# Eight small tables instead of five fetched by matmul in two of four quarters, and dense rows in four row groups

### What is the reference?

```python
e = stack([tbl_f[ids[:, f]] for f in range(26)], axis=1)         # 512 x 26 x 32
x1 = einsum('bik,bjk,hij->bhk', e,  e, W1) + b1[None, :, None]   # 128 x 26 x 26
x2 = einsum('bik,bjk,hij->bhk', x1, e, W2) + b2[None, :, None]   # 128 x 128 x 26
z = concatenate([x1, x2], axis=1).sum(-1)                        # 512 x 256
h = concatenate([z, dense_ctx], axis=1)                          # 512 x 272
h = relu(h @ W_top1 + b_top1)                                    # 512
h = relu(h @ W_top2 + b_top2)                                    # 256
y = h @ W_top3
```

### What was edited?

Eight tables (13 to 17, 19 to 21) go by matmul in quarters 0 and 2, five in quarters 1 and 3; so 18 gathers in quarters 0 and 2, 21 in the others. The first quarter's ids are broadcast by matmul with the identity instead of a DMA, and ids and `w2` are loaded in more pieces. The dense products move behind the `v` products; the weights' and inputs' 16 dense rows stand at partitions 0, 32, 64 and 96, one group for each of the four products, and nothing is padded with zeros. Three of their four copies out of PSUM move from ScalarE to VectorE, ahead of `fold_v`. Sixteen idle products with the identity are added on TensorE.

```diff
-OF, NF, RP = 13, 5, 10
+OF, NF, RP = 13, 9, 10
+SMALL = list(ROWS)          # 13..17, 19, 20, 21
+NS, NSV = 5, 3
+NALL = NS + NSV
+WIDE = (0,2)
+WARM_LOADS, WARM_LISTS = 6, 10
-FETCH_AT, LAY_AT = 10, 18
+FETCH_AT, LAY_AT = 10, 17
...
+def marked(q):
+    return SMALL[:NALL if q in WIDE else NS]
+def until(q):
+    return sum(len(marked(r)) for r in range(q))
...
# candidates_of(q)
-                    pe.wait_ge(tables_in, 16 * NF)
-                    pe.wait_ge(d_out, M1)
+                    pe.wait_ge(tables_in, 16 * NALL)
...
+                if q in WIDE and q > 1:
+                    pe.wait_ge(z2_ready, q - 1)
+                    pe.wait_ge(z1_ready, q - 1)
-                for f in range(NF):
+                for j, f in enumerate(marked(q)):
...
# TensorE, before the v products
-            pe.wait_ge(dense_in, 32)
-            for m in range(M1):
-                nc.tensor.matmul(bank[4 + m][:, 0:(NQ - 1) * P], wt1_d[:, m * P:(m + 1) * P],
-                                 dense[:, 0:NQ - 1].rearrange("p q s -> p (q s)"), start=True, stop=True)
+            keep_warm(WARM_LOADS, 0)
+            pe.wait_ge(small_cast, 1)
+            for j, f in enumerate(marked(0)):
+                mm = nc.tensor.matmul(spread_ids(j), at(ident[0:NF], f - OF, (0, NA)), ids_small_f[:], start=True, stop=True)
...
# TensorE, after the v products
+            pe.wait_ge(masked_ready, NALL)
+            pe.wait_ge(dense_in, 32 * M1)
+            for m in range(M1):
+                nc.tensor.matmul(bank[4 + m][:, 0:(NQ - 1) * P], wt1_d[m * SQ:m * SQ + ND],
+                                 dense[m * SQ:m * SQ + ND, 0:NQ - 1].rearrange("p q s -> p (q s)"), start=True, stop=True)
+            keep_warm(WARM_LISTS, 3)
...
# mlp_first(q)
+                if q + 2 in WIDE:
+                    pe.wait_ge(masked_ready, until(q + 3))
...
# mlp_first_of_dense
-                    nc.tensor.matmul(h1_out(NQ - 1, m), wt1_d[:, m * P:(m + 1) * P], dense[:, NQ - 1, :], start=True, stop=False)
+                    nc.tensor.matmul(h1_out(NQ - 1, m), wt1_d[m * SQ:m * SQ + ND],
+                                     dense[m * SQ:m * SQ + ND, NQ - 1, :], start=True, stop=False)
...
# GpSimd
-            nc.gpsimd.memset(wt1_d[:], 0.0).then_inc(padded, 1)
-            nc.gpsimd.memset(dense[:], 0.0).then_inc(padded, 1)
...
# VectorE, after last_group(0)
+            for m in range(1, M1):
+                dve.wait_ge(d_filled, m + 1)
+                nc.vector.tensor_scalar(dense_h1[:, m, :], bank[4 + m][:, 0:(NQ - 1) * P], bt1[:, m:m + 1], None,
+                                        ALU.add).then_inc(d_out_late, 1)
             fold_v(False)
             fold_v(True)
```

More of the change, by code:

```diff
@@ L19 @@
 M1, M2 = N1 // P, N2 // P
-OF, NF, RP = 13, 5, 10
-ROWS = {13: 1250, 14: 1000, 15: 1000, 16: 1250, 17: 1000}
+OF, NF, RP = 13, 9, 10
+ROWS = {13: 1250, 14: 1000, 15: 1000, 16: 1250, 17: 1000, 19: 1250, 20: 1000, 21: 1250}
+SMALL = list(ROWS)
[3 more added lines that the diff above has]
+WARM_LOADS, WARM_LISTS = 6, 10
 NA = 125
-FETCH_AT, LAY_AT = 10, 18
+FETCH_AT, LAY_AT = 10, 17
 CLEAR = SQ * (F + 1) * NG // 2
@@ L38 @@
 ORDER = [f for c in range(3) for f in range(FIRST[c], FIRST[c] + N_OF[c])]
-assert sorted(ORDER) == list(range(F)) and FIRST[2] <= OF and OF + NF <= FIRST[2] + NA2
+assert sorted(ORDER) == list(range(F)) and all(FIRST[2] <= f < FIRST[2] + NA2 for f in SMALL[:NS])
+assert SMALL[:NS] == list(range(SMALL[0], SMALL[0] + NS)) and SMALL[NS:] == list(range(SMALL[NS], SMALL[NS] + NSV))
+assert FIRST[1] < SMALL[NS] and SMALL[-1] < FIRST[1] + NV
 LIST1 = [0, 36, 72]
@@ L52, with gathers @@
 NPART = 3
-def gathers(part):
-    return [f for f in (range(U0, NU), range(V0, NUV), range(A0, F))[part] if not OF <= ORDER[f] < OF + NF]
+def marked(q):
+    return SMALL[:NALL if q in WIDE else NS]
+def until(q):
+    return sum(len(marked(r)) for r in range(q))
+def gathers(q, part):
+    return [f for f in (range(U0, NU), range(V0, NUV), range(A0, F))[part] if ORDER[f] not in marked(q)]
 G1, G2 = 4, 8
@@ L92, in build @@
         emb = sb("emb", [P, NQ, F * K])
-        ids_row = sb("ids_row", [NA, NQ, NF * P], I32)
-        hot = ids_row[:].bitcast(F32)
+        early = sb("early", [P, B])
+        y_sb = early[0:1, :]
+        ids_small, ids_small_f = early[0:NF, 0:P].bitcast(I32), early[0:NF, P:2 * P]
+        low_f, quot, quot_big, quot_rp = (
+            early[:, 2 * P + i * NF * NQ:2 * P + (i + 1) * NF * NQ].rearrange("p (f q) -> p f q", f=NF) for i in range(4))
+        hot_first = sb("hot_first", [NA, NALL * P])
+        ids_row = [None, *(sb(f"ids_row{q}", [NA, len(marked(q)) * P], I32) for q in range(1, NQ))]
+        hot_of_quarter = [hot_first[:], *(r[:].bitcast(F32) for r in ids_row[1:])]
         marks_sb = sb("marks_sb", [P, 2 + RP])
         low_id = sb("low_id", [P, NF, NQ])
-        low_f, quot, quot_big, quot_rp = (sb(n, [P, NF, NQ]) for n in ("low_f", "quot", "quot_big", "quot_rp"))
         mask = sb("mask", [P, NF, NQ, RP])
-        table_sb = sb("table_sb", [NA, NF, RP * K])
+        table_sb = sb("table_sb", [NA, NALL, RP * K])
         emb_t = sb("emb_t", [P, 2, NSLOT, SQ])
         prod_0 = sb("prod_0", [P, SQ * NP])
-        v_or_prod_1 = sb("v_or_prod_1", [P, F * NCOL])
+        v_or_prod_1 = sb("v_or_prod_1", [P, max(F * NCOL, SQ * NP + NALL * RP * K)])
         vmat = v_or_prod_1[:]
@@ L112, in build @@
         w1_sb = sb("w1_sb", [P, F, F])
-        from_first = w1_sb[0:NA].rearrange("p a b -> p (a b)")[:, 0:NF * P]
         w1_pairs = sb("w1_pairs", [P, NCOL])
         wgt1 = sb("wgt1", [P, F + 1, P])
-        masked_0, masked_1, masked_2 = (a[:, o:o + NF * RP * K].rearrange("p (f b k) -> p f b k", f=NF, b=RP) for a, o in (
-            (wgt1[:].rearrange("p a c -> p (a c)"), 0), (emb_t[:].rearrange("p a f t -> p (a f t)"), 0), (v_or_prod_1, SQ * NP)))
+        masked_0, masked_1, masked_2 = (a[:, o:o + n * RP * K].rearrange("p (f b k) -> p f b k", f=n, b=RP) for a, o, n in (
+            (wgt1[:].rearrange("p a c -> p (a c)"), 0, NALL), (emb_t[:].rearrange("p a f t -> p (a f t)"), 0, NS),
+            (v_or_prod_1, SQ * NP, NALL)))
         masked_of = (masked_0, masked_1, masked_2, masked_2)
@@ L130, in build @@
         wt1 = sb("wt1", [P, 2, N1])
-        wt1_d = sb("wt1_d", [P, N1])
+        wt1_d = sb("wt1_d", [P, P])
         wt2 = sb("wt2", [P, M1, N2])
@@ L135, in build @@
         dense_h1 = sb("dense_h1", [P, M1, (NQ - 1) * P])
+        from_first = dense_h1[0:NA].rearrange("p m s -> p (m s)")[:, 0:NALL * P]
+        w1_flat = w1_sb[:].rearrange("p a b -> p (a b)")
         h1_sb = sb("h1_sb", [P, M1, P])
         h2_sb = sb("h2_sb", [P, M2, P])
-        y_sb = sb("y_sb", [1, B])
         bank = [ctx.enter_context(nc.psum_tensor(f"bank{i}", [P, 512], F32)) for i in range(8)]
@@ L145, in build @@
         z2_bank, z1_bank, h1_bank = bank[5:8]
-        ids_in = sem("ids_in")
+        ids_in = [sem(f"ids_in{i}") for i in range(2)]
+        small_in = sem("small_in")
+        small_cast = sem("small_cast")
+        spread = sem("spread")
         w1_in = sem("w1_in")
         cols_in = sem("cols_in")
-        w2_in = [sem(f"w2_in{i}") for i in range(2)]
+        w2_in = [sem(f"w2_in{c}") for c in range(3)]
         mlp_in = sem("mlp_in")
-        padded = sem("padded")
         dense_in = sem("dense_in")
@@ L155, in build @@
         d_out = sem("d_out")
+        d_out_late = sem("d_out_late")
         h1_summed = sem("h1_summed")
@@ L223, in build, with candidates @@
         GRAM_MOVES = 1 + NA2
-        def candidates(q, f):
-            return bank[f if q else 4 + f % 4][:, 0:RP * K]
+        def candidates(q, j):
+            if q == 0:
+                return bank[4 + j % 4][:, 0:RP * K]
+            return (bank[j] if j < NS else h1_bank)[:, 0:RP * K] if j <= NS else (z1_bank, z2_bank)[j - NS - 1][:, P:P + RP * K]
         def h1_out(q, m):
@@ L232, in h2_out, with spread_ids @@
             return bank[(4, 7)[m]][:, 0:P] if q == NQ - 1 else z1_bank[:, (1 + m) * P:(2 + m) * P]
+        def spread_ids(j):
+            return bank[4 + j // 4][0:NA, j % 4 * P:(j % 4 + 1) * P]
         y_out = z1_bank[0:1, 3 * P:4 * P]
@@ L237, in _ @@
         def _(sp):
-            sp.dma_start(idx[:], ids.rearrange("(q p) f -> p q f", p=P)).then_inc(ids_in, 16)
+            ids_q = ids.rearrange("(q p) f -> p q f", p=P)
+            sp.dma_start(idx[:, 0], ids_q[:, 0]).then_inc(ids_in[0], 16)
+            sp.dma_start(ids_small[:], ids_of[:, 0:P]).then_inc(small_in, 16)
             sp.dma_start(cols_sb[:], columns).then_inc(cols_in, 16)
             sp.dma_start(marks_sb[:], marks).then_inc(marks_in, 16)
[L241 to L247, removed]
-                    for f in range(NF):
-                        n = ROWS[OF + f] // RP
-                        sp.dma_start(table_sb[0:n, f], tables[OF + f].rearrange("(a b) k -> a (b k)", b=RP)).then_inc(tables_in, 16)
+            sp.dma_start(idx[:, 1:], ids_q[:, 1:]).then_inc(ids_in[1], 16)
```

(129 more changed lines are left out.)

### Where does the old version spend its time?

The page is one execution under the profiler, slowest core; times in us unless marked ns, Lnnn a source line. Parts: engine busy times, 40 slices in busy tenths (PEclk is TensorE's granted clock), DMA queues, the critical chain, the costliest instruction groups (busy, mean ns, idle before and its releaser), DMA issues.

```text
span 154.8 us, 5408 instructions
## 1 busy us (share of the span) xinstructions
PE 127.9 (83%) x2350; PEld 111.0 (72%) x2350; DVE 84.8 (55%) x264; ACT 85.1 (55%) x186; POOL 90.2 (58%) x92
## 2 busy tenths in 40 slices
PE   0069999760799597999999999998999299999993
PEld 0035666430798466997999897897989199989992
DVE  0533959799999288999950957861075602000000
ACT  4355737989345329595355877323667643460031
POOL 4777777777887877877777777777774000000000
PEclk9999999999579999999999999999999969999999
DMA  5965457811000510100111411001231000031000
GB/s 158 397 92 167 114 104 163 211 41 17 13 10 15 114 24 15 19 13 13 17 17 17 115 25 16 13 17 17 57 74 26 4 0 6 4 75 37 11 0 1
DMA packets 10175, 8.71 MB, mean 56 GB/s; under 512 B 3165, under 2 KB 8967, under 8 KB 10152
## 3 DMA queue, kind: packets, MB, share of 16 engines
q1 hardware_dynamic: 7032, 4.94, 12.9%
q0 software_dynamic: 2688, 1.38, 6.9%
q10 hardware_dynamic: 432, 2.05, 3.4%
HBM read 6.59 MB, written 0.00 MB: 43 GB/s over the span
## 4 chain that ended last, share of the span: by engine, by line
POOL 56%; PE 18%; issue 17%; DMA 4%; ACT 2%; POOLq 1%; DVE 1%
POOL emb L284 56%; PE bank L366 5%; PE bank L387 4%; DMA emb<-in_tbl,idx 2%; DMA idx<-in_ids 2%; PE bank L350 2%; ACT diag L527 1%; PE bank L434 1%; PE bank L442 1%; POOLq L84 1%; PE bank L390 1%; PE bank L411 1%; PE bank L427 1%; PE bank L424 1%; PE bank L419 1%
## 5 line engine op out<-in xcount | busy, mean ns | idle before, releaser
L284 POOL DMA_INDIRECT emb<-in_tbl,idx x84 | 88.6, 1055 | 27.3 <-issue 25.3
L480 ACT ACTIVATE sums<-bank 128x432 f32<-128x432 f32 x32 | 17.1, 533 | 25.0 <-PE bank L366 24.8
L387 PE MATMUL bank<-sums,wgt 128*128 128x128 f32 x208 | 24.3, 277 | 1.7 <-ACT sums L480 0.9
L387 PEld LDWEIGHTS bank<-sums,wgt 128*128 128x128 f32 x208 | 23.5, 192 | 2.8 <-ACT sums L480 1.8
L527 ACT ACTIVATE diag<-emb_t 32x256 f32<-32x256 f32 (+1 forms) x48 | 24.0, 500 | 0.4
L366 PE MATMUL bank<-diag,prod 128*32 128x108 f32 x512 | 17.2, 282 | 7.0 <-ACT diag L527 5.9
L366 PEld LDWEIGHTS bank<-diag,prod 128*32 128x32 f32 x512 | 14.3, 120 | 8.7 <-issue 8.4
L713 DVE STREAM_TRANSPOSE emb_t<-emb 128x256 f32<-128x256 f32 (+3 forms) x24 | 8.0, 370 | 19.4 <-DMA emb<-in_tbl,idx 19.4
L366 PE MATMUL bank<-diag,v_or_prod 128*32 128x108 f32 x512 | 16.2, 276 | 1.9 <-ACT diag L527 1.9
L324 PE MATMUL bank<-w_pairs,sums 128*128 128x352 f32 x52 | 15.9, 460 | 1.2 <-ACT v_or_prod L569 1.2
L672 DVE TENSOR_TENSOR v_or_prod<-v_or_prod 128x40 f32<-128x40 f32 (+18 forms) x71 | 16.6, 312 | 0.3
(11 more groups left out here) (89 smaller groups left out, 171.2 us busy)
## 6 DMA issues: line engine op xcount, KB each, us to landing
sums<-in_w_t ACTq DMA_DIRECT2D x2, 832.0 KB, 6.0
emb<-in_tbl,idx POOLq DMA_INDIRECT x84, 3.4
sums<-sums_raw SPq DMA_DIRECT2D x8, 160.0 KB
ids_row<-in_ids_of SPq DMA_DIRECT2D x4, 312.5 KB
wt<-in_W_top SPq DMA_DIRECT2D x2, 512.0 KB, 8.8
gram<-sums_raw SPq DMA_DIRECT2D x40, 8.0 KB
table_sb<-in_tbl SPq DMA_DIRECT2D x3, 125.0 KB
w_sb<-in_w ACTq DMA_DIRECT2D x1, 338.0 KB, 3.1
```

Of the source, the lines that this page charges most:

```text
L284: nc.gpsimd.indirect_dma_start(out=emb[:, q, f * K:(f + 1) * K], out_offset=None, in_=tables[ORDER[f]], in_offset=bass.IndirectOffsetOnAxi ...
L387: nc.tensor.matmul(z2_bank[:, 0:P], wgt1[:, l, :], sums1[:, l, :], start=(l == 0), stop=False)
L480: nc.scalar.activation(sums1[:, :, n * G1 * NG:(n + 1) * G1 * NG].rearrange("p l (t g) -> p l t g", g=NG), sum1_banks[n % 3][:, 0:G1 * W1] ...
```

### How long did it take before?

| what | value |
|---|---|
| median of 3 runs | 155.54 us (154.34 to 156.58) |
| profiled execution, own time | 156.63 us |
| its span in the trace | 154.8 us |
| TensorE busy (matmul) | 127.9 us, 83% |
| GpSimd busy | 90.2 us, 58% |
| VectorE busy | 84.8 us, 55% |
| ScalarE busy | 85.1 us, 55% |
| mean granted TensorE clock | 0.967 of full |

### What did the forecast say?

GpSimd's 84 gathers bound the chain, but TensorE was almost saturated from 62 us. Sum: +1.5 in quarter 1, -1.95 - 1.1 in quarter 3, about -1 from dense products and clock: -2.5 us, giving 153.0 us, range 149.0 to 157.0.

### Faster or slower?

The kernel now needs 1.7% more time.

Over 20 runs each, the changed kernel took 158.59 us (median; 156.62 to 160.83) and the kernel before 156.35 us (153.91 to 159.54). The ratio is 1.0172 with a 95% interval of 1.0128 to 1.0216: slower by 1.7%, and 1.6 us over the top of the predicted range. Single runs of one kernel fall into a faster and a slower state, and every ratio in this document is taken from the faster runs alone, so it is not the quotient of the medians. The profiled execution has a span of 156.7 us.

A forecast was written before the change was run, and what follows sets the result against it.

The forecast's parts named there:

- within 2%: Whole kernel: time within 2% of the kernel before, chance 0.47; faster by over 2% had 0.40, slower 0.13.
- +1.5 us in quarter 1: Start of quarter 1: candidates of quarter 2 wait for z, lists start 3 to 4 us later, less 2 us gained.
- its slower case: VectorE's extra work eats the front gain, TensorE's clock falls while waiting for z: about 159 us; slower had chance 0.13.
- Gathers are worth less than their share of the chain: TensorE, almost saturated from 62 to 120 us: six gathers fewer return only 1.95 us waiting and 1.1 us in quarter 3.
- The 8 us taken off GpSimd: GpSimd's gathers: six fewer, about 1.35 us each, remove 8 us, and the first starts sooner.
- The front gains about 2 us: Before quarter 1: quarter 0's lists could start 2 us sooner; 2 us gained on VectorE by quarter 1's start.
- About -1 us from smaller dense products and clock: TensorE: dense products, four side by side, and a higher clock together save about 1 us.

### Why was the prediction wrong?

The prediction was 153.0 us, 149 to 157, with 47% on "within 2%"; the change takes 158.59 us, ratio 1.0172. Its range was missed on the slow side, and a slow-down clear of noise was measured where a gain of 2.5 us was forecast. The measured ratio itself lies within 2%, the outcome it gave the best chance, but its sum had the sign wrong.

**The main cause** is one wait at the start of quarter 1. In quarter 2's fetch all eight table products wait until ScalarE has copied `z` of quarter 0 out of the two banks that the last two of them use, and ScalarE does that only after it has laid quarter 1. TensorE stands idle for 2.36 us, its granted clock falls to 0.50, and the eight products take 6.24 us. With the wait put only in front of the two products that need it, the kernel took 154.45 us, 0.985 of the kernel before (0.971 to 0.999), against 1.017 (1.013 to 1.022) for the change as it was made; nothing else differed.

**+1.5 us in quarter 1: the step that failed.** The prediction saw that all eight products would wait for the copy of `z`, took them at full clock, 4.6 us, and so had the lists of quarter 1 start 3 to 4 us later, less 2 us gained ahead of them. Its net of +1.5 us measured +4.42 us. From the end of `z` to the start of the lists, 2.62 us before became 8.53 us. Of these 5.9 us, 2.36 us is the wait, 1.70 us the three products more (4.56 less 2.86 us), 1.68 us the half clock (6.24 less 4.56 us); the rest is 0.2 us. The 4.56 us was measured with nine idle products put into the wait: the clock stayed at 1.00, and the kernel took 157.11 us, level with the one before (1.001, 0.994 to 1.008). So the half clock is the largest part that the sum left out. Two smaller ones are that only 1.48 of the 2 us were gained, and that the prediction's own figures make the delay 4.1 us (71.9 and 4.6 against 72.4 us), not 3 to 4.

The prediction named the fall of the clock, but only in its slower case, and there it asked that VectorE also eat the whole front gain. It did not need to: the front gain was in hand. That this case's 159 us is close to the 158.59 us measured is therefore in part luck.

**Gathers are worth less than their share of the chain: right.** The prediction said that TensorE is nearly saturated from 62 us on, so that six gathers fewer give back a 1.95 us wait in quarter 3 plus 1.1 us of low clock. The wait went, and the first 64 products of that quarter fell from 2.93 to 1.81 us. From the start of quarter 1's lists to the start of quarter 3's `z` the loss shrank from 4.42 to 2.19 us, by 2.2 us and not by 3.1 us; longer waits for the `gram` copies took 1.0 us back. With eight tables in quarter 0 alone, three gathers fewer than before, quarter 3 did not wait either in the execution that was profiled, and the kernel took 0.970 of the time before (0.962 to 0.978).

The 8 us taken off GpSimd were less sure than that. The last gather started 4.0 us sooner (113.21 us, before 117.22 us), and the first one hardly sooner at all (4.32 and 4.37 us). In the kernel with the wait moved, which has the same gathers, the last one started at 107.87 us.

**The front gains about 2 us: nearly right, by another way.** `z` of quarter 0 started 1.48 us sooner. The lists of quarter 0 started not 2 us sooner but 0.16 us; 0.89 us came from their first 64 products, which ran partly at the higher clock (2.22 us in place of 3.11 us). The gain does not rest on that clock: with the wait moved, and with idle products in it, the lists started 1.1 and 1.0 us sooner than in the kernel before, ran at the low clock (3.10 and 3.02 us), and `z` still started 1.2 us sooner. VectorE began its first fetch 1.7 us sooner (19.28 us, before 21.00 us), but the fetch was 2.6 us longer (masking eight candidates 4.20 us, before 2.58 us; adds 2.68 us, before 1.87 us), which ate that head start, as the prediction feared.

Moving the 5.27 us of dense products out of the front also gave less than it seems. The weight products began 6.0 us sooner (8.24 us, before 14.27 us), but the first ten took 8.79 us in place of 6.08 us. Up to about 14 us they ran at half their later rate in the changed kernel: ScalarE copied four of them 1.17 us apart, and the next six in 3.42 us, 0.57 us each. The granted clock reads 1.00 over all of that stretch, so the profile does not say why.

**About -1 us from smaller dense products and clock: too much.** The last quarter's dense products, four side by side, took 0.50 us where they took 1.06 us. From the start of the last `z` to the end the kernel gained 0.29 us. The Trainium skill, "TensorEngine Tiling (Array Packing)", section Theoretical Speedup, puts products of at most 32 rows at up to four times; this pair of rows shows 2.1 times, on eight small passes. The dense products of the other three quarters took 0.93 us in place of 5.27 us, but before they ran ahead of 14 us, at 1.28 us each, twice the 0.6 us of the nearly as wide weight products behind them, so that pair does not show what the arrangement is worth.

**Not in the sum at all:** waits for the `gram` copies. The changed kernel has one of 1.46 us in quarter 1 and one of 0.98 us in quarter 2; the kernel before has one of 1.43 us, in quarter 2. The other kernels have two or three each, of 0.3 to 2.1 us. No run isolated them, but they are not what made the change slow: with the wait for `z` moved there were still 1.61 and 0.71 us of them, and the span was 4.4 us shorter.

### What carries over to other kernels?

When an engine is saturated behind the point of the change, look for what a new wait costs at the end: here 4.0 us less at the start of quarter 1's lists came out as 4.4 us less span. For TensorE add what the clock takes behind the wait: price the work there at the half clock, not by rows of a busy stretch (1.7 us for eight products here). Put a wait in front of the first instruction that needs it and not in front of the group; here six of eight products had no need of it. And ask how many items have to leave a queue before its consumer stops waiting. Three gathers replaced in quarter 0 took the kernel from 0.986 (five tables everywhere) to 0.970; three more, replaced in quarter 2, brought the wait, and even with that wait moved the kernel stood at 0.985. Neighbouring intervals overlap (0.973 to 1.000, 0.962 to 0.978, 0.971 to 0.999), so neither step is clear of noise by itself.

### What did the runs show of the hardware?

Six gathers fewer, about 1.25 us each by the spacing of undisturbed ones, would by an estimate have ended GpSimd's run 7.5 us sooner; the last one started at 113.21 us in place of 117.22 us, 4 us. The length of a gather is not fixed: with the same 78 gathers the last one started at 107.87 us when the wait was moved and at 110.69 us when it was filled with idle products. While VectorE folds weights (38.8 to 52.0 us) single gathers became far longer, up to 3.92 us where an undisturbed one takes 0.94 us. GpSimd's timeline of the changed kernel there:

```profile
40.46 3.92 POOL L323 DMA_INDIRECT emb<-in_tbl,idx  x1 [0.30 <-issue]
44.68 2.68 POOL L323 DMA_INDIRECT emb<-in_tbl,idx  x1 [0.30 <-issue]
...
53.95 0.94 POOL L323 DMA_INDIRECT emb<-in_tbl,idx  x1 [0.30 <-issue]
```

The kernel before has the same over its folding, up to 2.53 us. The Trainium skill, "SBUF — State Buffer", section "SBUF: two separate sides", describes a port pair shared by VectorE and GpSimd that one of them holds for a whole instruction; for a VectorE instruction with two inputs in SBUF, as in the folding, it says so only against a GpSimd instruction that reads SBUF. These rows would fit it, but no run took the folding away, so it is not shown here that the port is the reason.

The clock did not follow the idle stretch at once. In the changed kernel TensorE waited 2.58 us ahead of the first lists, and the granted clock fell only after they had begun (busy and granted clock, by two microseconds):

```profile
38.00:40.00 2.00, 0.34 (x15) 1.00 0.14 21
40.00:42.00 2.00, 2.00 (x76) 0.71 0.07 12
42.00:44.00 2.00, 2.00 (x71) 0.50 0.03 8
44.00:46.00 2.00, 2.00 (x113) 0.94 0.05 8
```

In the kernel with the wait moved it fell before they began (0.78 from 38.0 to 38.5 us and 0.50 behind that, lists at 38.73 us). So the ten idle products that the change puts ahead of these lists, with 2.58 us of standing still behind them, did not avoid the dip. The nine put into quarter 1's wait, with 0.41 us behind them, did: the clock stayed at 1.00.
